# Self-attention's q, k and gate projections in four banks of six heads, with a new order of every engine's turn

## The diff under test

The heads of q and k are 16 + 8 = 24; they were computed as three banks of eight heads (512 columns) and now are four banks of six (384 columns). The eight gate columns, before a ring job of their own, are columns 384 to 391 of the first bank. The columns of `w_attn` are ordered to match on the host. The gates' two cumulative sums share one bank (`gsum`). The ring still has 22 jobs in a turn, in another order: both first banks, then `AV0` and `AV1`, then gate sums and output transposes, `qk2`, `tr2`, `tr3`, `qk3`, `AV2`, `AV3`, the output projection, the four q/k transposes, and `v`. ScalarE does the decay exponentials ahead of the q/k copies. VectorE does all four `spread`s in one turn, after the output projection's add, with the last `weigh` behind them. GpSimd does both normalisations in the same turn, the second between the third and fourth row scaling, and `hide` ahead of the first.

The diff, with its context cut:

```diff
--- before.py
+++ after.py
@@ -432,6 +432,10 @@
     B, x_sb, ident, pow_half, sem = sh.B, sh.x_sb, sh.ident, sh.pow_half, sh.sem
 ...
     QC, KC = NQ * HD, NKV * HD
+    RH = 6
+    RC = RH * HD
+    GA = RC
+    VA = 4 * RC + 8
     G = QC + 2 * KC
 ...
 
@@ -459,8 +463,8 @@
         xT_hi = sb("xT_hi", [P, KD, P], F32R)
 ...
         zero_row = sb("zero_row", [P, D])
-        t1 = [sb(f"t1_{j}", [P, 8, 2, 32]) for j in range(3)]
-        t2 = [sb(f"t2_{j}", [P, 8, 2, 32]) for j in range(3)]
+        t1 = [sb(f"t1_{j}", [P, RH, 2, 32]) for j in range(4)]
+        t2 = [sb(f"t2_{j}", [P, RH, 2, 32]) for j in range(4)]
         qkT = [sb(f"qkT_{i}", [P, 12, P]) for i in range(2)]
 ...
         z = sb("z", [P, 8])
@@ -488,7 +492,7 @@
         yT_lo = sb("yT_lo", [P, 8, P], F32R)
 ...
         x_in = [sem("x_in0"), sem("x_in1")]
-        w_in = [sem(f"w_in_{n}") for n in ("g", "q0", "q1", "k", "v")]
+        w_in = [sem(f"w_in_{n}") for n in ("qk0", "qk1", "qk2", "qk3", "v")]
         wp_in, tab_in, lnw_in, clear_seen = sem("wp_in"), sem("tab_in"), sem("lnw_in"), sem("clear_seen")
 ...
         ident_done = sem("ident_done")
@@ -508,11 +512,11 @@
 
 ...
 
-        w_parts = [slice(G, G + 8), slice(0, 512), slice(512, QC), slice(QC, QC + KC), slice(QC + KC, G)]
-        part_of = {"g": 0, "q0": 1, "q1": 2, "k": 3, "v": 4}
-
-        mid = ["xT", "tr0", "tr1", "g", "q0", "AV0", "q1", "gcol", "grow", "AV1", "yT0", "yT1", "k", "wproj", "tr2", "tr3",
-               "QT0", "AV2", "QT1", "AV3", "QT2", "v"]
+        w_parts = [slice(0, RC + 8), *(slice(RC * j + 8, RC * j + RC + 8) for j in range(1, 4)), slice(VA, VA + KC)]
+        part_of = {"qk0": 0, "qk1": 1, "qk2": 2, "qk3": 3, "v": 4}
+
+        mid = ["xT", "tr0", "tr1", "qk0", "qk1", "AV0", "AV1", "gsum", "yT0", "yT1", "qk2", "tr2", "tr3", "qk3", "AV2", "AV3",
+               "wproj", "QT0", "QT1", "QT2", "QT3", "v"]
 
 ...
             return 0 <= b - 1 < B
@@ -521,15 +525,14 @@
             return 0 <= b - 2 < B
 ...
         def turn_jobs(b):
-            gone = ((() if -1 <= b < B - 1 else ("xT", "q0", "q1", "k", "g", "v", "QT0", "QT1", "QT2", "gcol", "grow"))
+            gone = ((() if -1 <= b < B - 1 else ("xT", "qk0", "qk1", "qk2", "qk3", "v", "QT0", "QT1", "QT2", "QT3", "gsum"))
                     + (() if rows_at(b) else tuple(f"{n}{g}" for n in ("tr", "AV") for g in range(4)))
 ...
         jobs = Plan(ring, ring_filled, 0, -1, B + 1, turn_jobs, {
-            "xT": (xT_done, 1, 2), "q0": (rope_done, 3, 4), "q1": (rope_done, 3, 5), "k": (rope_done, 3, 6),
-            "g": (z_done, 1, 2), "v": (v_done, 1, 2), "QT0": (qkT_done, 3, 4), "QT1": (qkT_done, 3, 5), "QT2": (qkT_done, 3, 6),
-            "gcol": (gate_col_done, 1, 2), "grow": (gate_row_done, 1, 2),
+            "xT": (xT_done, 1, 2), "v": (v_done, 1, 2), "gsum": (gate_row_done, 1, 2),
+            **{f"qk{j}": (rope_done, 4, 5 + j) for j in range(4)}, **{f"QT{j}": (qkT_done, 4, 5 + j) for j in range(4)},
             **{f"tr{g}": (aT_done, 4, g - 3) for g in range(4)}, **{f"AV{g}": (y_done, 4, g - 3) for g in range(4)},
 ...
         })
@@ -555,13 +558,13 @@
             xv = x.rearrange("b t d -> t b d")
 ...
             w_cols = w_attn.rearrange("(k p) n -> p k n", p=P)
-            for n in range(1, 5):
+            for n in range(5):
                 sp_.dma_start(stage[:, :, w_parts[n]], w_cols[:, :, w_parts[n]]).then_inc(w_in[n], 16)
 ...
             for it in jobs.turns(sp_, LOOP):
-                if it.has("gcol"):
+                if it.has("gsum"):
 
 ...
                     sp_.sem_inc(gate_seen, 1)
@@ -606,7 +609,7 @@
             def scores(it, o):
 ...
                 if o == 0:
-                    pe.wait_ge(qkT_done, it.at(3, 3))
+                    pe.wait_ge(qkT_done, it.at(4, 4))
                 if it.rep > 0:
 ...
                 for k in range(4):
@@ -649,18 +652,21 @@
 
 ...
                 bank = it.start(pe, f"QT{j}")
-                pe.wait_ge(rope_added, it.at(3, 4 + j))
-                for c in range(4):
+                pe.wait_ge(rope_added, it.at(4, 5 + j))
+                for c in range(RH // 2):
                     last = nc.tensor.transpose(bank[:, c * P:(c + 1) * P], t1[j][:, 2 * c:2 * c + 2, :, :].rearrange("p h e i -> p (h e i)"),
 ...
             def gate_sums(it):
-                bank = it.start(pe, "gcol")
+                bank = it.start(pe, "gsum")
                 pe.wait_ge(lg_done, it.at(1, 2))
-                nc.tensor.matmul(bank[0:8, 0:P], lg[:], until[:], start=True, stop=True).then_inc(ring_filled, 1)
-                bank = it.start(pe, "grow")
+                nc.tensor.matmul(bank[0:8, P:2 * P], lg[:], until[:], start=True, stop=True)
                 nc.tensor.matmul(bank[:, 0:8], until[:], lg[:], start=True, stop=True).then_inc(ring_filled, 1)
+
+            def qk_part(it, j):
+                cols = w_parts[j]
+                qk_cols(it, f"qk{j}", cols.start, cols.stop - cols.start)
 
 ...
             pe.wait_ge(const_done, 1)
@@ -682,40 +688,36 @@
                     turn_rows(it, 1)
 ...
                     pe.wait_ge(xT_done, it.at(1, 2))
-                    qk_cols(it, "g", G, 8)
-                    qk_cols(it, "q0", 0, 512)
+                    qk_part(it, 0)
+                    qk_part(it, 1)
                 if rows:
                     attend(it, 0)
+                    attend(it, 1)
                 if nxt:
-                    qk_cols(it, "q1", 512, 512)
                     gate_sums(it)
-                if rows:
-                    attend(it, 1)
                 if out:
 ...
                 if nxt:
-                    qk_cols(it, "k", QC, 512)
+                    qk_part(it, 2)
+                if rows:
+                    turn_rows(it, 2)
+                    turn_rows(it, 3)
+                if nxt:
+                    qk_part(it, 3)
+                if rows:
+                    attend(it, 2)
+                    attend(it, 3)
                 if out:
 ...
                     project(bank[:, 0:D], yT_hi, yT_lo, wp_hi, wp_lo, slice(0, D), 8).then_inc(ring_filled, 1)
-                if rows:
-                    turn_rows(it, 2)
-                    turn_rows(it, 3)
                 if nxt:
-                    qk_turn(it, 0)
-                if rows:
-                    attend(it, 2)
-                if nxt:
-                    qk_turn(it, 1)
-                if rows:
-                    attend(it, 3)
-                if nxt:
-                    qk_turn(it, 2)
-                    qk_cols(it, "v", QC + KC, 512)
+                    for j in range(4):
+                        qk_turn(it, j)
+                    qk_cols(it, "v", VA, KC)
 
 ...
         def _(act):
@@ -750,15 +752,15 @@
 
 ...
                 bank = it.filled(act, f"QT{j}")
-                nc.scalar.copy(qkT[(it.rep + 1) % 2][:, 4 * j:4 * j + 4, :].rearrange("p a b -> p (a b)"),
-                               bank[:, :]).then_inc(qkT_done, 1)
+                n = RH // 2
+                nc.scalar.copy(qkT[(it.rep + 1) % 2][:, n * j:n * j + n, :].rearrange("p a b -> p (a b)"),
+                               bank[:, 0:n * P]).then_inc(qkT_done, 1)
 
             def take_gates(it):
-                bank = it.filled(act, "gcol")
+                bank = it.filled(act, "gsum")
                 if it.rep >= 0:
                     act.wait_ge(gate_out, it.at(16, 16))
-                nc.scalar.copy(gate_col[:], bank[0:8, 0:P]).then_inc(gate_col_done, 1)
-                bank = it.filled(act, "grow")
+                nc.scalar.copy(gate_col[:], bank[0:8, P:2 * P]).then_inc(gate_col_done, 1)
                 nc.scalar.mul(gate_row[:], bank[:, 0:8], 0.5).then_inc(gate_row_done, 1)
 ...
             def take_decay(it):
@@ -771,8 +773,6 @@
                                                 bias=gate_row[:, h:h + 1], scale=-0.5)
 ...
 
-            w_gates = w_attn.rearrange("(k p) n -> p k n", p=P)[:, :, w_parts[0]]
-            act.dma_start(stage[:, :, w_parts[0]], w_gates).then_inc(w_in[0], 16)
             act.dma_start(cos_sb[:], rope_cos).then_inc(tab_in, 16)
 ...
             act.dma_start(lnw_sb[:], ln_w2).then_inc(lnw_in, 16)
@@ -813,29 +813,23 @@
                     nc.scalar.activation(sp[:], ez[:], ACT.Ln, bias=1.0).then_inc(sp_done, 1)
 ...
                     take_rows(it, 0)
+                    take_rows(it, 1)
                 if nxt:
 ...
                     split_high(4)
-                if rows:
-                    take_rows(it, 1)
                 if out:
 ...
                     take_turn(it, 3)
-                if nxt:
-                    take_qk(it, 0)
-                if rows:
                     take_rows(it, 2)
-                if nxt:
-                    take_qk(it, 1)
-                if rows:
                     take_rows(it, 3)
                 if nxt:
-                    take_qk(it, 2)
                     take_decay(it)
+                    for j in range(4):
+                        take_qk(it, j)
```

(64 more changed lines are left out.)

## The program it belongs to

```python
qkvg = x @ w_attn                                  # 256 -> 16*64 q, 8*64 k, 8*64 v, 8 gates
log_g = jax.nn.log_sigmoid(6.906768 + qkvg[..., QKV:])
q = _rope(q)
k = _rope(k)                                       # t * cos + rot * sin
log_G = cumsum(log_g)                              # per kv head, repeated for 2 q heads
s = jnp.einsum('bthd,bshd->bhts', q, k) * scale
logits = 2 * jnp.log(jnp.abs(s) + 1e-30) + log_G[:, :, :, None] - log_G[:, :, None, :]
a = exp(logits - max), causal
y = (a @ v) / (sum(a) + 1e-06)
y = (y - mu) / jnp.sqrt(var + 1e-09) * ln_w        # per head of 64
x = x + y.reshape(B, T, 16 * 64) @ w_proj
```

## Where the time went without the edit

| | before |
|---|---|
| median of 3 runs | 1721.53 us (1720.99 to 1721.7) |
| the profiled execution's own time | 1723.7 us |
| span of that execution | 1722.0 us |
| mean granted TensorE clock | 0.962 |
| PE busy | 1582.9 us (92%) |
| DVE, ACT, POOL busy | 1123.8, 905.1, 796.7 us (65%, 53%, 46%) |
| 300 to 450 us of the span: PE, DVE, ACT, POOL busy | 147.78, 107.94, 99.25, 110.23 us of 150 |

### Its profile

How to read it: one execution, slowest core, us unless ns; L and a number is a source line. 1 busy time by engine, 2 the same in 40 slices (tenths; PEclk the granted TensorE clock), 3 DMA queues, 4 the chain that set the end, 5 groups by cost and what they waited for, 6 DMA issues and landing times. The chain is left out here.

```text
span 1722.0 us, 39427 instructions
## 1 busy us (share of the span) xinstructions
PE 1582.9 (92%) x12564; PEld 1398.6 (81%) x12565; DVE 1123.8 (65%) x2423; ACT 905.1 (53%) x2183; POOL 796.7 (46%) x711
## 2 busy tenths in 40 slices
PE   6799999999999999699999999999899779999990
PEld 4688888888888887589899898988899668888880
DVE  5777777777677776387777777778877663223532
ACT  3566666666666666254444444444355556444440
POOL 3677777777777777322222222222255544003505
PEclk8899999999999999799999999999999889999995
DMA  5111111111111111130000000000011413224523
GB/s 190 52 52 46 51 53 43 43 43 43 43 43 43 43 43 65 32 111 8 7 6 6 6 12 6 6 6 7 8 44 44 157 43 127 84 73 118 177 89 116
DMA packets 69600, 94.27 MB, mean 55 GB/s; under 512 B 8224, under 2 KB 57504, under 8 KB 69536
## 3 DMA queue, kind: packets, MB, share of 16 engines
q1 hardware_dynamic: 62688, 76.58, 14.0%
q0 software_dynamic: 6144, 16.79, 3.2%
q10 hardware_dynamic: 704, 0.07, 0.0%
HBM read 59.59 MB, written 33.82 MB: 54 GB/s over the span
## 5 line engine op out<-in xcount | busy, mean ns | idle before, releaser
L1674 POOL TENSOR_TENSOR p<-p,rden 128x512 f32<-128x512 f32 x128 | 131.3, 1047 | 371.1 <-DVE rden L1526 371.1
L2034 DVE TENSOR_TENSOR hT_lo<-ring,hT_hi 128x512 fp32r<-128x512 f32 x78 | 53.9, 691 | 164.8 <-ACT hT_hi L1923 164.7
L733 ACT ACTIVATE aT<-ring 128x512 f32<-128x512 f32 x128 | 75.8, 619 | 144.3 <-PE ring L623 144.3
L2085 POOL DMA_INDIRECT yg<-ys_dram,take_at x64 | 62.2, 972 | 183.5 <-SPq L1803 106.2
L601 PE MATMUL ring<-wa_lo,xT_hi 128*128 128x512 f32 (+1 forms) x320 | 131.3, 410 | 6.3 <-DVE xT_lo L952 6.3
L1023 POOL TENSOR_TENSOR t<-t 128x512 f32<-128x512 f32 x96 | 124.4, 1309 | 27.3 <-DVE t L858 27.1
L633 PE MATMUL ring<-v,aT 128*128 128x65 f32 x1024 | 133.9, 274 | 2.3 <-ACT aT L733 1.1
L633 PEld LDWEIGHTS ring<-v,aT 128*128 128x128 f32 x1024 | 127.4, 193 | 9.7 <-issue 2.4
L1029 POOL TENSOR_TENSOR f_sb<-var_y,pow_half 128x8 f32<-128x8 f32 x64 | 115.2, 1800 | 21.4 <-DVE var_y L888 21.4
L602 PE MATMUL ring<-wa_hi,xT_lo 128*128 128x512 f32 (+1 forms) x320 | 120.7, 377 | 0.0
L603 PE MATMUL ring<-wa_hi,xT_hi 128*128 128x512 f32 (+1 forms) x320 | 120.7, 377 | 0.0
(11 more groups left out here) (236 smaller groups left out, 5325.3 us busy)
## 6 DMA issues: line engine op xcount, KB each, us to landing
gate_all<-gate_dram SPq DMA_DIRECT2D x32, 512.0 KB, 4.2
in<-xs_dram SPq DMA_DIRECT2D x78, 128.0 KB
ys_dram<-y_out SPq DMA_DIRECT2D x78, 128.0 KB
xs_dram<-zero_row SPq DMA_DIRECT2D x26, 256.0 KB, 3.7
in<-in_ctx SPq DMA_DIRECT2D x16, 256.0 KB, 2.7
raw<-in_w SPq DMA_DIRECT2D x1, 4096.0 KB, 15.1
w_raw<-in_w SPq DMA_DIRECT2D x8, 512.0 KB, 5.4
out<-yg SPq DMA_DIRECT2D x32, 128.0 KB, 1.7
```

The lines of the kernel that those rows point to most:

```text
L1674: nc.gpsimd.tensor_tensor(p_sb[i][:], p_sb[i][:], rden[:, i, :].rearrange("p (h o) -> p h o", o=1).to_broadcast([P, 4, P]), ALU.mult).then ...
```

## Timing with the edit

Change in run time: -2.2%.

The kernel after took 1683.07 us (median of 4 runs, 1681.59 to 1683.5) against 1721.62 us for the kernel before in the same runs: a ratio of 0.9775, 95% interval 0.9763 to 0.9787, 38.5 us faster.

A forecast was written before the change was run, and what follows sets the result against it. TensorE was taken to bound the self-attention loop; savings less new waits gave about 1.0 us a turn, 31 us over some 31 turns, less 1 or 2 us at the start: 1692 us, range 1674 to 1713.

The forecast's parts named there:

- main cause: Self-attention loop: TensorE sets the pace, about 20.8 us a turn and seldom idle; about 1.0 us a turn comes off.
- The projections' work: TensorE, self-attention: four 384-wide banks replace three wide ones and the gate bank, 4.4 us for 5.1, 0.7 less.
- The wait for yT_lo: TensorE ahead of the output projection: the 0.28 us wait goes, as two banks, two transposes and two attends stand between.
- The merged gate sums: Gate sums in the self-attention turn: merging them saves 0.1 to 0.2 us.
- New waits on the ring: Self-attention ring: qk3 waits on yT_lo and yT0 on the second rope, adding 0.1 to 0.2 us a turn.
- The start: Start of self-attention: two wider weight parts must be split first, costing 1 or 2 us.
- ScalarE's earlier decays: ScalarE does decays before v, so VectorE's 2.52 us wait for xT_hi shrinks and weigh, ropes and gate logarithm come earlier.
- The way to the slower side: VectorE's slow weighing delays yT_lo and the fourth bank 1.5 us a turn, giving 1737 us; chance of slower 0.08.

## Afterwards

### Why the prediction was right

The forecast was 1692 us, with 1674 to 1713 as its range; 1683.07 us was measured. Its main cause held: TensorE sets the pace of the self-attention loop, so what is taken off TensorE's turn is taken off the whole. Its size was too small, 1.0 us a turn against 1.45 measured (20.75 to 19.30 us), and it undervalued the order of the other engines' work.

**The main cause.** TensorE had 1.45 us less to issue and to wait for in each steady turn of self-attention. The 31 turns together were 42.3 us shorter, and 3.0 us were lost at the stage's start. The largest term, 0.72 us a turn, is nearly all the gates' own bank. Its six matmuls of 8 columns start 0.11 us apart and hold TensorE for 0.67 us; in the first bank of six heads the gate columns ride along. With only this bank put back in the kernel after, and the two gate sums in two banks again, the kernel took 1707.07 us against 1683.07, with a turn of 20.02 us. Four banks of six heads cost about what three of eight did (4.50 against 4.55 us); their use is that 384 + 8 columns fit a PSUM bank of 512 and 512 + 8 don't. The Trainium skill ("PSUM — Partial Sum Buffer", The four PSUM rules) says that the output of one matmul fits in one bank, 512 fp32 columns. The banks here are that wide, and no run tried more. The Trainium skill ("TensorE: Matmul & The Clock Gate", LDWEIGHTS (loading the stationary operand)) gives a weight load in ns as its columns over 1.2, so as an estimate 107 ns for 128 columns. The 0.11 us between the starts of the 8-column matmuls agree.

**The projections' work** was put at 0.7 us a turn less, from a bank of 384 columns at 1.1 us. It measured 0.72, with banks of 1.06 to 1.16 us; this term was right.

**The wait for yT_lo** (the low part of the transposed outputs, which VectorE makes) ahead of the output projection was put at 0.28 us, as the profile's wait record has it, and it went: VectorE now ends it 2.9 us before the projection starts. By starts it was 0.43 us: the third bank held TensorE for 1.92 us where its matmuls need 1.49. This term was mis-sized, because the record shows only a part of the time between two starts.

**The merged gate sums** were to save 0.1 to 0.2 us. This was wrong: they took 0.56 us before and after. With the sums in two banks again in the new order, sums and output transposes together took 0.07 us more.

**Nothing was forecast for the attends and transposes**, and they gave 0.3 us: attends 3.68 to 3.52, row transposes 0.87 to 0.79, q/k transposes 1.32 to 1.22. The second attend of before held TensorE for 1.12 us, since the output transposes behind it take the bank that VectorE's second rope was reading until 356.87, and they started at 357.01. With four banks of six heads in the old order that wait was gone and the same attend took 0.92, so about 0.2 us was this wait. The attends gained nothing from standing in pairs: 3.52 us in the kernel after, 3.49 in that old order. The transposes did: with three banks of eight heads in the new order, the q/k transposes in a row took 1.23 us, against 1.32 between attends before, and in the old order with four banks the row transposes took 0.87 as before, 0.79 in the new.

**New waits on the ring** were put at 0.1 to 0.2 us a turn: the fourth bank on yT_lo and the output transposes on the second rope. Neither cost anything, as the jobs ahead of both take what they take elsewhere. The second was not new: the ring had it before, it is the 0.2 us above, and the new order removed it. The mis-sized wait, the gate sums, the attends and transposes, and these waits together make the 0.45 us by which the turn was missed.

**The start** was to cost 1 or 2 us for splitting wider weight parts. It costs 3.0 us, and the larger reason is another: ScalarE now waits 6.88 us for the first sequence's gates to come back by DMA before it copies that sequence's q and k, and the projection of v waits for these copies. The decays themselves start as early as before (28.24 against 28.73 us). In two kernels with the same weight parts and the decays behind the copies, the first copy of v came at 31.9 and 30.6 us; it came at 34.1 us in the kernel after and at 31.1 before.

**What the order does** was judged too lightly. The prediction took ScalarE's earlier decays for something that shortens VectorE's 2.52 us wait for xT_hi. That wait did shrink, to 0.18 us in the turn shown and 0.31 in the mean of the loop. But it called the change a move ahead of v, where the decays had stood before too; what is new is that they stand ahead of the q/k copies. And they carry 1.17 of the 1.45 us a turn: with only the decays put back behind the q/k copies, the kernel took 1719.85 us, a turn of 20.47 us. GpSimd works in order and has `hide` (the causal mask on the decays) ahead of both normalisations, so the second output transpose then waits for the normalised rows yn (0.95 us on the record, 1.17 us by starts). With hide moved behind the first normalisation as well it took 1694.9 us, a turn of 19.73 us. The 0.43 us that remain are a wait of the same transposes for VectorE's second rope (0.42 us by starts). It comes late through xT_hi and the weighing, and through one VectorE instruction that lasted 0.67 us in place of 0.16; these two were not told apart.

**Banks and order need each other.** The banks with the old order: 1708.64 us, 0.63 us a turn less than before. The order with the old banks: 1722.78 us, 0.17 us a turn less. Together 1.45. (In the second the whole, 1722.78 against 1722.01 us, shows none of the 0.17, as its first four turns took 5.4 us more at a lower granted clock, 0.85 against 0.89.) In the first, TensorE waits 0.66 us for the gates' logarithm, which the second attend covers in the new order; in the second, it waits 0.58 us for the squares of the rows, which the fourth bank covers.

**The way to the slower side** was VectorE's weighing, slow beside GpSimd's long run of normalisations and row scalings, that delays yT_lo and with it the fourth bank by 1.5 us a turn. The slow weighing came, the delay did not, and it was near:

```profile
358.87 1.54 DVE L863 SCALAR_TENSOR_TENSOR r<-abs,decay 128x512 f32<-128x512 f32 x1
...
361.35 1.29 DVE L875 TENSOR_TENSOR yT_lo<-ring,yT_hi 128x512 fp32r<-128x512 f32 x2
```

The first step of a weigh took 1.54 us, where two others in this turn took 0.68. VectorE then ended yT_lo at 362.64, and the fourth bank, which takes the PSUM bank that yT_lo is read from, started at 362.72, 0.08 us later. In the next turn 0.18 us lay between. The normalisation has more room: the second one ends 2.12 us before TensorE wants it, and decays that are late by about 3 us use that up.

### What to carry to other kernels

Where TensorE is full, look for small matmuls with a bank to themselves: here one of 8 columns took 0.11 us and one of 384 columns 0.18, and splitting the wide jobs so that the small columns fit beside them is worth having at equal wide work. Cutting the work pays in full only once the chains that the removed jobs covered (here a logarithm over two engines, the squares) have other TensorE work in front of them; write down for each wait what stands there instead. On engines that are half idle the place of a job still matters, as everything behind a waiting instruction waits too: before moving one, follow every job behind it to the next TensorE job that needs it, and count the room in microseconds.

### What the runs showed of the hardware that was not expected

A VectorE instruction with two SBUF inputs took much longer here while GpSimd worked on a large tile. In the kernel with the decays late and hide in its place, the subtraction that forms the gates' logarithm, 8 elements a partition, lasted 0.88 us, in each of the 22 turns from 150 to 600 us, where it lasted 0.16 before; VectorE's row and GpSimd's beside it:

```profile
351.26 0.88 DVE L965 SCALAR_TENSOR_TENSOR lg<-z,sp 128x8 f32<-128x8 f32 x1
...
351.08 1.04 POOL L1012 TENSOR_TENSOR r<-r,rinv 128x512 f32<-128x512 f32 x1
```

Both end within 0.02 us of each other, at 352.14 and 352.12. In the kernel after, the same instruction took 0.15 us at 357.80 and 0.369 us in the mean of the loop. Likewise the first step of a weigh took 0.68 us at 351.16, beside GpSimd's power of 8 elements, and 1.54 us at 358.87, beside the last of two row scalings in a row (358.83 to 359.86); it ended 0.55 us after it. The Trainium skill ("VectorE: DVE Perf Modes", Two Vector instructions with no wait between them) speaks of a second SBUF read interface of VectorE that is shared with GpSimd, through which the second of two SBUF inputs is read; these rows fit it, but no run isolated it. In the kernel after TensorE didn't wait for it, but only 0.08 us were left ahead of the fourth bank.
